# The order of work in a DLRM tower with a compressed interaction network: emb_split, main, and the steps at a turn

## The chip, the cores and the metric

The kernel runs on one core of a Trainium2 chip. The metric is the device time of one execution in microseconds (us); the execution that the profiler took on the chip is told apart from the runs that were only timed. The engines are TensorE (PE, with its weight loads PEld), VectorE (DVE), ScalarE (ACT), GpSimd (POOL) and SyncE (SP), which here only issues DMAs.

## The reference

For 512 rows, 39 embedding tables of 16 columns are looked up by `ids`, which gives e, 512 x 39 x 16. Two layers of pairwise products follow, then a small tower:

```python
for W in (W0, W1):          # x starts as e; B=512, D=16, F=39
    inter = (x[:, :, None, :] * e[:, None, :, :]).reshape(B, last * F, D)
    x = einsum('bid,hi->bhd', inter, W)      # h = 128
    outs.append(x.sum(axis=-1))
h = concatenate([outs, dense_ctx])           # 512 x 272
h = relu(h @ W_top1 + b_top1); h = relu(h @ W_top2 + b_top2); y = h @ W_top3
```

Ten tables have 1000 rows, eight 1250, and 21 have 12,500 or 125,000.

## The kernel before, in words

**Tiles, columns, steps.** The 512 batch rows are 4 tiles of 128. A tile is 4 columns of 32 rows (512 elements with the 16 of D), and a column is 4 steps, so a tile has 16 slots. Everything runs in one software pipeline over steps `n`; for tile t, `steps(t)` goes from n = -5, while slots 11 to 15 of tile t - 1 are still in work (slot n of tile t is slot n + 16 of tile t - 1), to n = 10. Tile 4 (`last`) has no slots of its own: its n from -5 to 5 finish tile 3. Each engine has its own `do_tile` (TensorE L525, ScalarE L771, VectorE L945) and does its instructions strictly in the order that is written there; semaphores tie them together.

**One slot.** `partners` (L428, L441) picks the second factor of the pairs by two matmuls with 0/1 weights into `sel_ps`; VectorE's `multiply` (L884, L893) multiplies it by `base_sb` into `prod`; ScalarE's `products_hi` (L721, copy at L689) rounds it to `prod_hi`; VectorE's `products_lo` (L899, L869) makes the remainder `prod_lo`; `main` (L448) adds six matmuls of 512 columns to x1_ps: for each half a of the slot w0_hi x hi, w0_hi x lo, w0_lo x hi (L460 to L462), all behind one wait for `lo_done`. A column's fourth slot has one matmul (L464). In step n TensorE does partners(n + 3) and main(n), ScalarE products_hi(n + 1), VectorE multiply(n + 2) and products_lo(n + 1).

**A column.** `base_rows(c + 1)` (L414, L418) makes the first factor of the next column in `t_ps`, and ScalarE's `take_base` (L711) copies it to `base_sb`. When a column is summed up, ScalarE's `take_x1` (L731) copies x1_ps to `x1_sb`, `transpose_x1` (L420) turns it through `t_ps`, and `take_x1T` (ScalarE L717, VectorE L912) makes `x1T_hi` and `x1T_lo`. base_rows and transpose_x1 share the one buffer t_ps, in the order of `t_uses` (L81).

**Second layer.** `gram(t, c, g)` (L468 to L481) multiplies a quarter of a column by the block-diagonal `e_diag[c]` into one of the two halves of `gz_ps`; ScalarE's `take_gram` (L735) copies each to `gram_sb`. A tile has 16 of them. `layer2` (L483) multiplies gram_sb by the 39 blocks of w1_sb (L489) in 5 blocks at n = 4 to 8; its first block waits for all 16 grams (L487). `take_z` (L917) brings the result out.

**A tile's embeddings.** `emb_split` holds the high and the low half of the tile's embeddings. It is one buffer. ScalarE's `split_emb` (L691) writes the high, VectorE's (L876) the low half, in three parts whose ends are PART_ENDS = [18, 29, 39] fields (L45). ScalarE waits for the lookups of each part. `transpose_emb` (L399, L410) turns it in four quarters into `embT`, at n = -4 of the tile; SP's `diagonals` (L344) waits for the last low part, writes emb_split to e_dram in 16 DMAs and reads it back into e_diag in 32. For tiles 1 to 3 split_emb runs at n = -5 (`BEGIN`).

**Lookups.** GpSimd issues 114 indirect DMAs (L378), one table and tile at a time, in the order of tiles and, inside one, of fields: 21, 29, 29 and 35 of them. The other small-table fields are found by one-hot matmuls in the prologue: `small_first` for tile 0, `spread_batch`, `hot_batch`, `find_batch` (L579), `pick_batch` (L989, L998) for three batches of eight of the tiles 1 to 3. Tile 1's lookups are fields 10 to 38. The results of batches are kept in gram_sb's memory. `keep_busy` (L631) repeats a matmul whose result is not used.

**Prologue.** VectorE: pick_batch(0), pick_batch(1), w0_lo, pick_batch(2), split_emb(0) (L1068 to L1078). TensorE: find_batch(1), find_batch(2), keep_busy(2, 512), a wait for the picking of all batches, then do_tile(0) with transpose_emb, base_rows(0), partners(0) to (2).

**Tail.** In tile 4 `tower1(m)` (L494) makes the first tower layer for the first 384 rows (columns E), m = 0 to 3 at n = 1 to 4; then layer2(4) whole, tower2, and the last 128 rows in fp32. z_high and z_low split its input, weights_high and weights_low its weights.

## Time and profile before

| | us |
|---|---|
| median of 3 runs | 266.24 (263.86 to 268.88) |
| profiled execution | 266.45 |
| its span, first to last instruction | 264.7 |
| TensorE busy in it | 232.7 |
| VectorE, ScalarE, GpSimd busy | 182.0, 164.2, 126.2 |

The mean granted clock of TensorE over the span is 0.961 of 2.4 GHz. In a timeline row the first number is the start in us from the span's start, the second the time to the end of the last of the xN instructions; in brackets stands how long the engine was idle ahead of it and what ended that. Matmuls overlap, so the distance from start to start is what one costs. Prologue: to about 42.5 us; tile 0: to about 79; then a tile each 47.6 us; the last steps and the tower from about 222.

### The profile page before, as it was taken

Reading aid. Unit: us, or ns where it says so; the run is one execution under the profiler, and the core shown is the slowest. Engines: PE = TensorE matmul, PEld = TensorE weight load, DVE = VectorE, ACT = ScalarE, POOL = GpSimd, SP = SyncE. Lnnn points to the kernel's source line nnn. Section 1 sums busy time; section 2 is a strip of 40 time slices with the busy share of each in tenths; the row PEclk is TensorE's granted clock in tenths of the full one; section 3 lists DMA queues with packets and bytes.
Section 4 is the critical chain, followed back from the end, with each engine's and each line's share of the span. In section 5 each row is a group of like instructions: output and inputs, shape, how many; then the busy total and the mean of one; then the engine's idle time right before and its main releaser. Section 6 shows DMA issues by size and latency. Waiting matters only on the chain.

```text
span 264.7 us, 3671 instructions
## 1 busy us (share of the span) xinstructions
PE 232.7 (88%) x1292; PEld 197.2 (75%) x1292; DVE 182.0 (69%) x210; ACT 164.2 (62%) x239; POOL 126.2 (48%) x118
## 2 busy tenths in 40 slices
PE   1898956967698999999899999998999999779996
PEld 1877653644386878898687889877788998669994
DVE  3486956697885789767779986678988669552200
ACT  5927514354549889624888963487898157789122
POOL 4778777887877787877778885000000000000000
PEclk9997967799779999999999999999999999999999
DMA  6996014222201332221033222002311100000000
GB/s 186 308 374 183 6 23 67 42 38 39 32 5 13 65 47 36 38 37 9 6 56 58 36 40 36 6 0 41 61 25 33 30 16 1 0 2 1 2 0 0
DMA packets 19559, 13.23 MB, mean 50 GB/s; under 512 B 13867, under 2 KB 18379, under 8 KB 19332
## 3 DMA queue, kind: packets, MB, share of 16 engines
q1 hardware_dynamic: 15892, 12.05, 18.5%
q0 software_dynamic: 3648, 0.94, 4.2%
q8 instruction: 10, 0.16, 0.3%
q14 instruction: 9, 0.07, 0.1%
HBM read 10.35 MB, written 2.62 MB: 49 GB/s over the span
## 4 chain that ended last, share of the span: by engine, by line
PE 64%; DVE 15%; ACT 13%; issue 5%; DMA 1%; SPq 0%; DVEq 0%; ACTq 0%
PE gz_ps L489 13%; PE x_ps L460 8%; ACT gram_sb L689 7%; PE x_ps L461 7%; PE x_ps L462 7%; PE sel_ps L441 6%; DVE prod_lo L869 4%; ACT prod_hi L689 3%; PE gz_ps L579 3%; PE gz_ps L479 3%; DVE gram_sb L989 2%; DVE prod L893 2%; PE gz_ps L481 2%; PE gz_ps L480 2%; PE t_ps L424 2%
## 5 line engine op out<-in xcount | busy, mean ns | idle before, releaser
L378 POOL DMA_INDIRECT emb<-tbl_dram,ids_sb x114 | 126.0, 1105 | 37.2 <-issue 34.5
L869 DVE TENSOR_TENSOR prod_lo<-prod,prod_hi 128x1024 fp32r<-128x1024 f32 x48 | 58.6, 1220 | 20.8 <-ACT prod_hi L689 20.8
L689 ACT ACTIVATE prod_hi<-prod 128x1024 fp32r<-128x1024 f32 x64 | 60.4, 948 | 19.5 <-DVE prod L893 17.9
L893 DVE TENSOR_TENSOR prod<-sel_ps,base_sb 128x1024 f32<-128x1024 f32 x48 | 58.5, 1221 | 10.2 <-PE sel_ps L441 8.7
L460 PE MATMUL x_ps<-prod_hi,w_hi 128*128 128x512 f32 x96 | 40.2, 419 | 7.0 <-DVE prod_lo L869 5.4
L689 ACT ACTIVATE gram_sb<-gz_ps 128x320 f32<-128x320 f32 x64 | 42.7, 775 | 4.5 <-PE gz_ps L481 4.4
L461 PE MATMUL x_ps<-prod_lo,w_hi 128*128 128x512 f32 x96 | 39.0, 406 | 0.0
L489 PEld LDWEIGHTS gz_ps<-gram_sb,w_sb 128*128 128x128 f32 x312 | 37.1, 192 | 2.4 <-ACT gram_sb L689 1.4
L462 PE MATMUL x_ps<-prod_hi,w_lo 128*128 128x512 f32 x96 | 38.8, 404 | 0.0
L489 PE MATMUL gz_ps<-gram_sb,w_sb 128*128 128x128 f32 x312 | 37.7, 276 | 0.1
L441 PE MATMUL sel_ps<-embT,sel_r 79*128 79x512 f32 x96 | 32.7, 424 | 2.5 <-DVE prod L893 2.5
L460 PEld LDWEIGHTS x_ps<-prod_hi,w_hi 128*128 128x128 f32 x96 | 18.6, 194 | 14.6 <-DVE prod_lo L869 5.1
L689 ACT ACTIVATE base_sb<-t_ps 128x512 f32<-128x512 f32 x16 | 9.6, 598 | 22.9 <-PE t_ps L418 19.8
L479 PE MATMUL gz_ps<-e_diag,x1T_hi 128*128 128x320 f32 x64 | 21.0, 328 | 1.4 <-DVE x1T_lo L869 1.4
L462 PEld LDWEIGHTS x_ps<-prod_hi,w_lo 128*128 128x128 f32 x96 | 18.8, 195 | 4.4
L461 PEld LDWEIGHTS x_ps<-prod_lo,w_hi 128*128 128x128 f32 x96 | 18.8, 196 | 3.8
L441 PEld LDWEIGHTS sel_ps<-embT,sel_r 79*128 79x128 f32 x96 | 17.0, 200 | 4.6 <-DVE prod L893 3.3
L481 PE MATMUL gz_ps<-e_diag,x1T_lo 128*128 128x320 f32 x64 | 19.9, 311 | 0.0
L480 PE MATMUL gz_ps<-e_diag,x1T_hi 128*128 128x320 f32 x64 | 19.8, 310 | 0.0
L689 ACT ACTIVATE x_sb<-x_ps 128x512 f32<-128x512 f32 x16 | 9.8, 611 | 13.7 <-PE x_ps L464 13.4
L479 PEld LDWEIGHTS gz_ps<-e_diag,x1T_hi 128*128 128x128 f32 x64 | 12.0, 188 | 4.8 <-DVE x1T_lo L869 1.7
L869 DVE TENSOR_TENSOR x1T_lo<-t_ps,x1T_hi 128x512 fp32r<-128x512 f32 x16 | 11.0, 691 | 6.1 <-ACT x1T_hi L689 5.6
(125 smaller groups left out, 299.8 us busy)
## 6 DMA issues: line engine op xcount, KB each, us to landing
e_dram<-emb_split SPq DMA_DIRECT2D x64, 40.0 KB
e_diag<-e_dram SPq DMA_DIRECT2D x128, 20.0 KB
w_sb<-w_dram SPq DMA_DIRECT2D x1, 2496.0 KB, 14.6
emb<-tbl_dram,ids_sb POOLq DMA_INDIRECT x114, 2.7
wt_sb<-wt_dram SPq DMA_DIRECT2D x2, 512.0 KB
gram_sb<-tables_a_dram SPq DMA_DIRECT2D x1, 640.0 KB, 4.2
gram_sb<-tables_b_dram SPq DMA_DIRECT2D x1, 640.0 KB, 6.5
prod<-w0a_dram SPq DMA_DIRECT2D x1, 448.0 KB, 7.1
```

The lines of the kernel that those rows point to most:

```text
L378: pool.indirect_dma_start(emb[:, tile, f * D:(f + 1) * D], None, tables[f], bass.IndirectOffsetOnAxis(ap=ids_sb[:, tile * F + f:tile * F + ...
L441: mm = nc.tensor.matmul(sel_ps[s % 2][:, a, :], selector(1 + 2 * s + a), column(c), start=True, stop=True)
L460: nc.tensor.matmul(x1_ps[:, :], w0_hi[:, k, :], hi, start=(k == 0), stop=False)
L461: nc.tensor.matmul(x1_ps[:, :], w0_hi[:, k, :], lo, start=False, stop=False)
L462: mm = nc.tensor.matmul(x1_ps[:, :], w0_lo[:, k, :], hi, start=False, stop=False)
L479: nc.tensor.matmul(o, x1T_hi[:, c % COLS, g, :], e_hi, start=True, stop=False)
L480: nc.tensor.matmul(o, x1T_hi[:, c % COLS, g, :], e_lo, start=False, stop=False)
L481: nc.tensor.matmul(o, x1T_lo[:, c % COLS, g, :], e_hi, start=False, stop=True).then_inc(g_done, 1)
L489: mm = nc.tensor.matmul(z_ps[:, 0:P], w1_sb[:, j, :], gram_sb[:, j, :], start=(j == 0), stop=(j == F - 1))
L689: return nc.scalar.activation(o, i, ACT.Copy)
L869: return nc.vector.tensor_tensor(o, whole, hi, ALU.subtract)
L893: nc.vector.tensor_tensor(prod[:, s, :, :], sel_ps[s % 2][:, :, :], base, ALU.mult).then_inc(mult_done, 1)
```

## The change

- PART_ENDS is [18, 35, 39] in place of [18, 29, 39].
- split_emb(t + 1), its three parts one by one, runs at n = 8, 9, 10 of tile t, on ScalarE and VectorE, in place of n = -5 of tile t + 1.
- main's high matmuls (hi by w0_hi, hi by w0_lo, for both halves) wait for `hi_done` alone and come first; the two of `lo` follow, behind a wait for `lo_done`.
- At the turn steps (n = 0, 4, 8 of tiles 0 to 3) base_rows(c + 1) and `between` (the grams of n = 0 to 3, the layer2 blocks of n = 4 to 8) come ahead of main. At the other steps they stay behind it.
- Prologue: VectorE does split_emb(0) straight behind pick_batch(1), and w0_lo behind that; pick_batch(2) and its gathers go to steps 6 and 7 of tile 0, find_batch(2) between partners(0, 1) and partners(0, 2); keep_busy(4, 512) in place of keep_busy(2, 512), behind a wait for `apart_done`; dense_high and dense_low at n = 6 and 10 in place of 4 and 5.
- Tail: tower1(0) at n = -1, tower1(1) to (3) at n = 1 to 3 in place of all four at 1 to 4; z_high and z_low at n = 10 of tile 3; weights_high(0) at n = -3, weights_low(0) at n = -2.

```diff
@@ -42,7 +42,7 @@
 WA, WB = SPAN_A * D, SPAN_B * D
-PART_ENDS = [SMALL, SMALL + 11, F]
+PART_ENDS = [SMALL, SMALL + 17, F]
 PARTS = len(PART_ENDS)
@@ -118,6 +118,7 @@
 Z_BEGIN, Z_STEPS = 4, 5
+SPLIT_AT = [8, 9, 10]
 
@@ -452,15 +453,18 @@
                     pe.wait_ge(x1_taken, count(tile, COLS, c))
-                pe.wait_ge(lo_done, count(tile, SLOTS, n + 1))
                 if s < LAST:
+                    pe.wait_ge(hi_done, count(tile, SLOTS, n + 1))
                     for a in range(2):
                         k = 2 * s + a
-                        hi, lo = prod_hi[:, s, a, :], prod_lo[:, s, a, :]
-                        nc.tensor.matmul(x1_ps[:, :], w0_hi[:, k, :], hi, start=(k == 0), stop=False)
-                        nc.tensor.matmul(x1_ps[:, :], w0_hi[:, k, :], lo, start=False, stop=False)
-                        mm = nc.tensor.matmul(x1_ps[:, :], w0_lo[:, k, :], hi, start=False, stop=False)
+                        nc.tensor.matmul(x1_ps[:, :], w0_hi[:, k, :], prod_hi[:, s, a, :], start=(k == 0), stop=False)
+                        nc.tensor.matmul(x1_ps[:, :], w0_lo[:, k, :], prod_hi[:, s, a, :], start=False, stop=False)
+                    pe.wait_ge(lo_done, count(tile, SLOTS, n + 1))
+                    for a in range(2):
+                        mm = nc.tensor.matmul(x1_ps[:, :], w0_hi[:, 2 * s + a, :], prod_lo[:, s, a, :],
+                                              start=False, stop=False)
                 else:
+                    pe.wait_ge(lo_done, count(tile, SLOTS, n + 1))
                     mm = nc.tensor.matmul(x1_ps[:, :], w0_hi[0:LROWS, CHUNKS, :], prod_hi[0:LROWS, s, 0, :],
@@ -470,6 +474,8 @@
                     pe.wait_ge(diag_in[c % COLS], count(tile, 16 * GB, 16 * GB if c >= 0 else 0))
+                if (tile, c, g) == (0, 0, 0):
+                    pe.wait_ge(picked_done, 4 + len(BATCHES))
                 if tile > 0 or g > 1:
@@ -522,6 +528,15 @@
 
+            def between(tile, n):
+
+                if tile > 0 and 0 <= n < 4:
+                    for i in range(2 * n, 2 * n + 2):
+                        gram(tile, i // NG - 2, i % NG)
+                if 0 < tile < TILES and Z_BEGIN <= n < Z_BEGIN + Z_STEPS:
+                    j = n - Z_BEGIN
+                    layer2(tile, j * F // Z_STEPS, (j + 1) * F // Z_STEPS)
+
             def do_tile(tile):
@@ -531,15 +546,23 @@
                     base_rows(tile, 0)
-                    for n in range(3):
+                    for n in range(2):
                         partners(tile, n)
+                    find_batch(2)
+                    partners(tile, 2)
                 for n in steps(tile):
                     c, s = divmod(n, STEPS)
+                    turn = s == 0 and n >= 0 and not last
 
...
                         partners(tile, n + 3)
+                    if turn:
+                        base_rows(tile, c + 1)
+                        between(tile, n)
                     if n < 0 or not last:
                         main(tile, n)
+                    if last and n == -1:
+                        tower1(0)
                     if n == -3 and not last:
@@ -547,22 +570,16 @@
                         base_rows(tile, 0)
-                    if s == 0 and n >= 0 and not last:
-                        base_rows(tile, c + 1)
                     if n in (SLOTS + BEGIN - 1, BEGIN):
...
                             gram(tile, -3, 2 * (n + 3) + g)
-                    if 0 <= n < 4 and not first:
-                        for i in range(2 * n, 2 * n + 2):
-                            gram(tile, i // NG - 2, i % NG)
-                    if last and 1 <= n <= M1 // P:
-                        tower1(n - 1)
-                    if Z_BEGIN <= n < Z_BEGIN + Z_STEPS and not first and not last:
-                        j = n - Z_BEGIN
-                        layer2(tile, j * F // Z_STEPS, (j + 1) * F // Z_STEPS)
+                    if not turn:
+                        between(tile, n)
+                    if last and 1 <= n < M1 // P:
+                        tower1(n)
                     if n == -2:
@@ -624,6 +641,7 @@
                     pe.wait_ge(picked_done, 5)
+                    pe.wait_ge(embT_done, 3)
                 for k, (_, f) in enumerate(BATCHES[i]):
@@ -640,9 +658,9 @@
             find_batch(1)
-            find_batch(2)
-            keep_busy(2, 512)
-            pe.wait_ge(picked_done, 4 + len(BATCHES))
+            pe.wait_ge(apart_done, len(BATCHES))
+            keep_busy(4, 512)
+            pe.wait_ge(picked_done, 4 + len(BATCHES) - 1)
             pe.wait_ge(consts_in, 3 * 16)
@@ -734,6 +752,8 @@
                 act.wait_ge(g_done, count(tile, SLOTS, NG * c + g + 1))
+                if c == -4 and g == 0 and tile == 1:
+                    act.wait_ge(small_done, gathered(TILES - 1))
                 if c == -4 and g == 0 and tile > 1:
@@ -806,14 +826,14 @@
                             take_gram(tile, -4, g)
-                    if n == BEGIN and not last:
-                        split_emb(tile)
-                    if first and n == 4:
+                    if n in SPLIT_AT and tile + 1 < TILES:
+                        split_emb(tile + 1, [SPLIT_AT.index(n)])
+                    if first and n == 6:
                         dense_high()
-                    if last and n == -2:
+                    if tile == TILES - 1 and n == 10:
+                        z_high()
+                    if last and n == -3:
                         weights_high(0)
-                    if last and n == 0:
-                        z_high()
                     if last and 2 <= n < 2 + M1 // P:
@@ -957,19 +977,24 @@
                         products_lo(tile, n + 1)
-                    if n == BEGIN and not last:
-                        split_emb(tile)
+                    if n in SPLIT_AT and tile + 1 < TILES:
+                        split_emb(tile + 1, [SPLIT_AT.index(n)])
+                    if first and n == 6:
+                        pick_batch(2)
+                    if first and n == 7:
+                        gather_batch(2)
                     if n == -1:
...
                         take_z(tile)
-                    if first and n == 5:
+                    if first and n == 10:
                         dense_low()
-                    if last and n == 0:
+                    if tile == TILES - 1 and n == 10:
+                        z_low()
+                    if last and n == -2:
                         weights_low(0)
-                        z_low()
                     if last and 2 <= n < 2 + M1 // P:
@@ -1054,6 +1079,9 @@
                      mask_l[:, BATCH * i:BATCH * i + n, :], n, SPAN_A)
+
+            def gather_batch(i):
+
                 for t, f, k, m in pieces(BATCHES[i]):
@@ -1065,8 +1093,10 @@
             nc.vector.tensor_copy(emb_split[:, :, SPLIT:], marks_sb[:, 2:3].unsqueeze(1).to_broadcast([P, D, 1]))
-            pick_batch(0)
-            pick_batch(1)
+            for i in range(2):
+                pick_batch(i)
+                gather_batch(i)
+            split_emb(0, range(PARTS))
             dve.wait_ge(w0_hi_done, 1)
@@ -1074,8 +1104,6 @@
                      w0_hi[64:96, CHUNKS, :].bitcast(F32)).then_inc(w0_ready, 1)
-            pick_batch(2)
-            split_emb(0)
             for t in range(TILES + 1):
```

## Rows read from the trace of the kernel before

**Rows 1.** The page: busy us (share) xinstructions of each engine.

```profile
PE 232.7 (88%) x1292; PEld 197.2 (75%) x1292; DVE 182.0 (69%) x210; ACT 164.2 (62%) x239; POOL 126.2 (48%) x118
```

**Rows 2.** Windows: stretch, its us, then busy (xinstructions) by engine, clock, DMA.

```profile
42.50:77.00 34.50, 25.54 (x85) 17.11 (x84) 28.67 (x29) 16.57 (x22) 27.18 (x25) 0.85 0.24 37
...
129.03:176.66 47.63, 45.67 (x268) 39.29 (x267) 37.74 (x41) 33.49 (x53) 27.58 (x24) 1.00 0.20 33
```

**Rows 3.** Timeline of tile 2's turn, TensorE, then ScalarE: start us, us, engine, line.

```profile
130.02 0.39 PE L462 MATMUL x_ps<-prod_hi,w_lo 128*128 128x512 f32 x1
...
131.55 1.10 PE L410 MATMUL gz_ps<-ident_sb,emb_split 128*79 128x128 f32 x8 [1.14 <-DVE emb_split L869]
...
132.92 0.64 PE L410 MATMUL gz_ps<-ident_sb,emb_split 128*79 128x128 f32 x4
...
133.81 0.50 PE L460 MATMUL x_ps<-prod_hi,w_hi 128*128 128x512 f32 x1 [0.25 <-DVE prod_lo L869]
...
134.15 0.40 PE L461 MATMUL x_ps<-prod_lo,w_hi 128*128 128x512 f32 x1
...
129.44 1.45 ACT L689 ACTIVATE emb_split<-emb 128x288 fp32r<-128x288 f32 x3
```

**Rows 4.** Timeline of step 0 of tile 2: TensorE, then VectorE.

```profile
141.69 0.50 PE L460 MATMUL x_ps<-prod_hi,w_hi 128*128 128x512 f32 x1 [0.55 <-ACT x_sb L689]
...
141.20 0.69 DVE L869 TENSOR_TENSOR x1T_lo<-t_ps,x1T_hi 128x512 fp32r<-128x512 f32 x1
```

**Rows 5.** Timeline of step 4 of tile 2: TensorE, then ScalarE.

```profile
152.21 0.40 PE L460 MATMUL x_ps<-prod_hi,w_hi 128*128 128x512 f32 x1
...
154.02 1.83 PE L489 MATMUL gz_ps<-gram_sb,w_sb 128*128 128x128 f32 x14
...
151.15 0.65 ACT L689 ACTIVATE x_sb<-x_ps 128x512 f32<-128x512 f32 x1
...
152.62 1.35 ACT L689 ACTIVATE gram_sb<-gz_ps 128x320 f32<-128x320 f32 x2
```

**Rows 6.** Timeline of the prologue and tile 0: VectorE, then TensorE.

```profile
32.46 1.23 DVE L989 TENSOR_TENSOR gram_sb<-gz_ps,gram_sb 128x1024 f32<-128x1024 f32 x1
...
51.08 1.23 DVE L869 TENSOR_TENSOR prod_lo<-prod,prod_hi 128x1024 fp32r<-128x1024 f32 x1 [2.09 <-ACT prod_hi L689]
...
36.37 1.97 PE L410 MATMUL gz_ps<-ident_sb,emb_split 128*79 128x128 f32 x8 [3.51 <-DVE emb_split L869]
```

**Rows 7.** Timeline: lookups on GpSimd, ScalarE's first read behind them, a VectorE subtraction.

```profile
29.37 0.94 POOL L378 DMA_INDIRECT emb<-tbl_dram,ids_sb  x1 [0.31 <-issue]
...
57.67 1.96 POOL L378 DMA_INDIRECT emb<-tbl_dram,ids_sb  x1 [0.30 <-issue]
...
63.69 0.94 POOL L378 DMA_INDIRECT emb<-tbl_dram,ids_sb  x1 [0.30 <-issue]
...
68.80 0.95 POOL L378 DMA_INDIRECT emb<-tbl_dram,ids_sb  x1 [0.30 <-issue]
...
161.87 1.76 POOL L378 DMA_INDIRECT emb<-tbl_dram,ids_sb  x1 [0.30 <-issue]
...
31.82 0.48 ACT L689 ACTIVATE emb_split<-emb 128x160 fp32r<-128x160 f32 x1 [1.79 <-DMA emb<-tbl_dram,ids_sb]
...
57.60 1.22 DVE L869 TENSOR_TENSOR prod_lo<-prod,prod_hi 128x1024 fp32r<-128x1024 f32 x1
```

**Rows 8.** Windows around the fall of the clock in tile 0.

```profile
60.00:69.00 9.00, 5.59 (x21) 3.25 (x19) 7.66 (x9) 4.88 (x7) 6.87 (x8) 1.00 0.25 39
...
69.60:76.30 6.70, 6.01 (x18) 4.35 (x17) 5.07 (x7) 2.68 (x5) 5.48 (x5) 0.51 0.11 14
```

**Rows 9.** Timeline of TensorE: partners(1, 0).

```profile
87.73 0.63 PE L441 MATMUL sel_ps<-embT,sel_r 79*128 79x512 f32 x2
```

**Rows 10.** Timeline of TensorE in the last steps: main(-3), gram(4, -2, 0).

```profile
227.12 0.50 PE L460 MATMUL x_ps<-prod_hi,w_hi 128*128 128x512 f32 x1 [1.44 <-DVE prod_lo L869]
...
234.03 0.41 PE L479 MATMUL gz_ps<-e_diag,x1T_hi 128*128 128x320 f32 x1 [1.42 <-DVE x1T_lo L869]
```

More of the change, by code:

```diff
@@ L689, in copy, with split_emb @@
                 return nc.scalar.activation(o, i, ACT.Copy)
-            def split_emb(tile):
-                for p in range(PARTS):
+            def split_emb(tile, parts):
+                for p in parts:
                     first, end = part(p)
@@ L774, in do_tile @@
                 if first:
-                    split_emb(tile)
+                    split_emb(tile, range(PARTS))
                     take_embT(tile, 0)
@@ L874, in take_embT, with split_emb @@
                 nc.vector.tensor_copy(*embT_quarter(0, q)).then_inc(embT_done, 1)
-            def split_emb(tile, parts=range(PARTS)):
+            def split_emb(tile, parts):
                 for p in parts:
@@ L959, in do_tile @@
                         products_lo(tile, n + 1)
-                    if n == BEGIN and not last:
-                        split_emb(tile)
+                    if n in SPLIT_AT and tile + 1 < TILES:
[4 more added lines that the diff above has]
+                        gather_batch(2)
                     if n == -1:
```

## The prediction

> **What bounds the kernel now.** I read the page's busy times first. TensorE is busy 232.7 us of a 264.7 us span [rows 1], so at most 32 us can be won by order alone, as no matmul is removed. The profiled execution took 266.45 us, 1.75 us more than its span; the median of the runs shown is 266.24 us, so a sum made on the span can be read against either.
>
> The view by windows says where those 32 us lie. In a steady tile TensorE is busy 45.67 of 47.63 us and VectorE 37.74 [rows 2]: TensorE-bound, with 2.0 us idle. From the first multiply of tile 0 to the last step before tile 1's turn TensorE has 25.54 of 34.50 and VectorE 28.67 [rows 2]: bound by VectorE and by what VectorE waits for. So the questions are what becomes of the prologue and tile 0, of the few holes in a steady tile, and of the tail. I follow TensorE's own timeline for the steady holes, and take as the marker of a tile the moment when `partners(tile, 0)` starts on TensorE: 87.73 in tile 1 [rows 9].
>
> **Tile turn (emb_split at steps 8, 9, 10 in place of -5).** Today the transposes of the new tile wait for emb_split's low half and start at 131.55 after 1.14 us idle. Then main(-3) starts at 133.81, 0.46 us later than the transposes' 0.43 us behind 132.92 would allow, since it waits for prod_lo [rows 3]. With the halves made three to five steps earlier the transposes follow main(-4), whose last matmul starts at 130.02, at about 130.27, which is 1.28 us sooner [rows 3], and the second wait goes too, as ScalarE no longer has 1.45 us of emb_split ahead of products_hi, and the high matmuls go ahead of the low ones. Main(-3)'s four high matmuls cover 0.93 us (start to start 0.23 us [rows 3]). Per turn 1.28 + 0.46 = 1.74 us gained. Turn 1 is in the tile-0 term below, so two turns count: **-3.5 us**. What is moved costs ScalarE 1.45 us [rows 3] and VectorE nearly as much, in the steps 8 to 10, where both have room (VectorE idle 9.9 us in a tile [rows 2]). SP's stores and the diagonal loads behind them start that much sooner, and collide with nothing there: the loads wait for g_done.
>
> **Turn steps: base_rows and `between` ahead of main.** At n = 0 base_rows(1) may only overwrite t_ps when x1T_lo of column -2 is out of it, and that ends at 141.20 + 0.69 = 141.89 [rows 4]. Today main(0) goes first and starts at 141.69, on x1_taken [rows 4]. New start about 141.95: 0.26 us lost, in tiles 1 to 3: **+0.8 us**. The chain behind it (base_sb, multiply(0), the low half, x1T_lo) hangs on base_rows(0), so it moves with TensorE and the loss stays.
>
> At n = 4 `between` is the first block of layer2, and that waits for all 16 grams of the last tile. ScalarE takes the last two after x1_sb (151.15, released by main(3)) and a prod_hi: the pair runs 152.62 to 153.97, and layer2 starts at 154.02 [rows 5]. Today main(4), from 152.21, and base_rows(2) stand ahead of it, 1.40 + 0.23 us, and nearly all the wait is hidden. Without main(4) base_rows(2) starts at 152.21, TensorE is ready at 152.44 and stands until 154.02. Today's hole there is about 0.18 us, the new one 1.58: 1.4 us lost, times three tiles, **+4.2 us**. Main(4) then comes behind layer2, and nothing later had a hole to give this back. Bounds: 0 if ScalarE gets there earlier by as much, 1.6 us a tile (main(4) and the hole) if later by a little; I take the trace's own 1.4, as x1_sb hangs on TensorE's main(3).
>
> At n = 8 nothing waits. In tile 0, base_rows ahead of main matters more: ScalarE sat for it, and VectorE behind that for 2.09 us at the first column (51.08 [rows 6]) and for 1.8 and 1.6 at the next two. This shortens tile 0 alone.
>
> **High matmuls ahead of low ones.** The number of matmuls and weight loads is the same. In a steady tile all lows are there before they are wanted, so I cost it at nothing; a wait that is already met shows no gap today (start to start stays 0.23). It adds 12 waits a tile, 48 in all. A matmul behind a wait that did stop it has its successor 0.34 us behind it instead of 0.23 [rows 3], so the bounds are 0 and 48 x 0.11 = 5.3 us. I take 0.
>
> **Prologue and tile 0.** VectorE now does pick_batch(2) at 32.46 and then emb_split, and the transposes start at 36.37 [rows 6]. Without pick and w0_lo ahead, emb_split's low halves start at 31.3 but the last one waits for ScalarE, which waits for the last lookup: its issue on GpSimd began at 29.37 and ScalarE's read at 31.82 [rows 7], 2.45 us later. With only four fields in the last part (64 columns in place of 160) I get low halves done at 32.7, transposes at 32.8, 3.6 us sooner. keep_busy(4) reaches 32.1, so TensorE's clock probably stays up and the chain to the first multiply takes 3.9 us instead of 6.2: first multiply at about 36.7 instead of 42.5. w0_lo fits in VectorE's wait for the transposes. find_batch(2) (2.05 us on TensorE) stands while VectorE multiplies.
>
> From there VectorE has today's 28.67 us [rows 2], less dense_low (1.36), plus pick and gather of batch 2 (2.5) and the three low halves (1.3), 31.1 us, and about 1.5 us of holes instead of 5.8. It ends step 10 at 36.7 + 31.1 + 1.5 = 69.3 instead of 77.
>
> But step 9 takes the fields 18 to 34 of tile 1 and step 10 the last four, and **those rows must have arrived**. GpSimd issues all lookups in one row with no regard to the rest: the 17th field of the middle part at 63.69, the last of tile 1 at 68.80 [rows 7]. Plus 2.45: 66.15 and 71.25. Both ScalarE and VectorE stand in order behind these waits: products_hi(12) and the grams on ScalarE, dense_low and multiply(13) on VectorE. So what the prologue gained is swallowed: last low half at 71.8, dense_low to 73.2, multiply(13) 73.2 to 74.4, then partners(15), main(12) at 74.75, low by 75.6.
>
> TensorE from there has partners(15), main(12), 16 transposes, main(13): 0.23 + 1.4 + 1.75 + 1.4 = 4.8 us at full clock. It was busy only some 1.5 of the 6.5 us before, though. Between 60 and 69 it was busy 5.59 of 9, and right behind that the clock fell: 0.51 granted from 69.6 to 76.3 [rows 8], which is 1.2 instead of 2.4 GHz. I expect the same stretch of 6 to 7 us here, and in it half the work: some 3 us more. Marker of tile 1: 74.5 + 4.8 + 3 = 82.3 instead of 87.73. **-5.4 us**. The Trainium skill (TensorE: Matmul & The Clock Gate, "HAM oscillation — how this bites in real kernels") says that a wait for data leaves the next stretch cold, and prices it at half the throttled time; by that 6.7 us cost 3.35, and the sum would be 0.35 us worse.
>
> The lookups' issues are 0.95 us long, 1.25 from start to start, but some last up to 1.96, as the one at 57.67; it started inside VectorE's prod_lo of 57.60 and ended 0.8 us behind its end [rows 7]. More such subtractions fall into tile 0 now, so the landing may come 1.5 us later, or as much sooner. The Trainium skill (GPSIMD Engine Reference, "1. Specifications") says that GpSimd shares its SBUF interfaces with VectorE, with contention at instructions with two SBUF inputs, as prod_lo is. The trace agrees.
>
> For tile 3 the last issue begins at 161.87 and lasts 1.76 [rows 7]: about 165.2. Behind it ScalarE has 0.2 us of emb_split and 1.05 of products_hi, so main(-4) of that turn can't start before about 166.6. Today it starts 1.4 us before 130.27 plus a tile's 47.63, at 176.5. So this binds only from a gain of 9.9 us on; by the sums here the gain is 3.8 us there (5.4 + 1.74 - 2 x 1.66).
>
> **Tail.** The wait for prod_lo ahead of 227.12 (1.44 us idle) becomes one for prod_hi, ready 1.3 us sooner; the lows must still wait for their input: 0.9 us gained, the high matmuls' length. The 1.42 us ahead of 234.03 (for x1T_lo) is filled by tower1(0) [rows 10], seven matmuls of 384 columns, 0.175 us apart as 384 / 512 of 0.23 says, 1.23 us long; its inputs are made in tile 3 and at -3, -2. So 1.2 us. tower1(3) still covers ScalarE's last grams. **-2.1 us**.
>
> **Sum:** -5.4 - 3.5 + 4.2 + 0.8 - 2.1 = -6.0 us. Span 258.7, and with 1.75 around it **260.4 us** (2.3% under 266.45).
>
> **Rivals.**
> 1. The clock does not fall behind the wait for lookups, or layer2's hole isn't there. The first gives 3 us more, 257.4; the second 4.2 us more, 256.2; both 253.2 (the lookups of tile 3 then nearly bind). For the clock: it held from 49 to 69 with TensorE busy little more than half of the time. Against: it fell at 69.6 after less idleness than I expect. For layer2's hole there is only the chance that ScalarE's order loosens; x1_sb's dependence speaks against it.
> 2. Slower: each of the 48 new waits inside main breaks the stream of weight loads, though met. From 6.0 / 48 = 0.125 us a wait it eats the gain, and at a whole matmul (0.23 us, 11 us in all) the time is 271.5. For it: 0.11 us behind a wait that stopped [rows 3]. Against: the waits ahead of partners and grams, met, leave no gap.
> 3. The halves in truth don't come sooner in tile 1, as the lookups land later: half of GpSimd's remaining issues of that tile stretched from 0.95 to 1.9 would land the last at about 76, and the gain of the tile-0 term is 0.7 instead of 5.4: 265.1.
> 4. GpSimd's rule above, other way: with VectorE waiting on the lookups, it doesn't stretch them, and they land up to 1.5 us sooner: 258.9.
>
> **Chances.** My forecast, within 258 to 263: 0.45. Rival 1: 0.30. Rival 2: 0.08, slower than before in three quarters of it and by more than 2% in half. Rival 3: 0.10. Rival 4: 0.07. The range reaches 254.5 to 264.5. About 2% is what a measurement can tell here, that is 260.9 and 271.6 on the median. The forecast's own share lies a little under half below 260.9; with rivals 1 and 4 this gives faster 0.57 (0.20 + 0.30 + 0.07), slower 0.04, same 0.39.
>
> **What would show it.** Right: emb_split of tile 1 on ScalarE waits at its last parts for the lookups' DMA, at about 66 and 71; GpSimd's issues stand where they were; the transposes of tiles 2 and 3 have no idle ahead of them; layer2's first block has some 1.5 us of idle ahead, released by gram_sb, three times; the clock is near 0.5 for some 6 us from about 72 on; a steady tile is as long as before, 47.5 us. Wrong: main's high to low matmuls 0.3 us apart; a steady tile of under 46.5 us; the marker of tile 1 above 85 or below 80; a tail, from the last marker on, that is not 2 us shorter.

## The result, and the profile after

The changed kernel takes 263.07 us (median of 20 runs, 262.24 to 264.31), the kernel before on the same chips 266.39 (20 runs, 263.47 to 269.99): a ratio of 0.992, 95% interval 0.9892 to 0.9948. It is faster, clear of the noise, by 3.3 us on these medians. The ratio uses fast executions alone (8 of the kernel before's 20 lie 1.8% or more above its fastest and are left out), and by it the gain is 0.8%, about 2.1 us. I forecast 6.0 us, 260.4 us: the time lies inside the range, but the gain is between a third and little more than half of what I had summed up.

The profiled execution has a span of 261.4 us. Busy times on its page, to be held against [rows 1]:

```profile
PE 231.2 (88%) x1296; PEld 196.8 (75%) x1296; DVE 182.3 (70%) x210; ACT 163.2 (62%) x239; POOL 126.3 (48%) x118
```

TensorE's work is the same but for 1.5 us, so its idle time fell from 32.0 to 30.2 us only. The chain of waits that ended last has a new member, the lookups on GpSimd, with 21% of the span:

```profile
PE 46%; POOL 21%; ACT 11%; issue 11%; DVE 8%; DMA 2%; DVEq 0%; ACTq 0%
...
POOL emb L379 21%; PE gz_ps L495 14%; ACT gram_sb L707 5%; PE x_ps L464 5%; PE x_ps L460 5%; PE x_ps L461 5%; ACT prod_hi L707 3%; PE sel_ps L442 3%; DVE prod_lo L889 3%; DVE prod L913 3%; PE gz_ps L485 2%; ACT embT L707 2%; PE gz_ps L487 2%; PE gz_ps L486 2%; PE t_ps L425 2%
```

Where the 3.3 us of span come from is seen by the marker, the start of partners(t, 0) on TensorE in tiles 1 to 3. Before it was at 87.73 [rows 9], 135.30 and 182.94. After:

```profile
84.54 0.63 PE L442 MATMUL sel_ps<-embT,sel_r 79*128 79x512 f32 x2
...
132.56 0.63 PE L442 MATMUL sel_ps<-embT,sel_r 79*128 79x512 f32 x2
...
180.48 0.63 PE L442 MATMUL sel_ps<-embT,sel_r 79*128 79x512 f32 x2
```

| stretch | before | after | gained | forecast |
|---|---|---|---|---|
| start to partners(1, 0) | 87.73 | 84.54 | 3.2 | 5.4 |
| two tiles, to partners(3, 0) | 95.21 | 95.94 | -0.7 | +0.2 |
| from there to the end | 81.76 | 80.92 | 0.8 | 0.4 |

The table accounts for the 3.3 us between the two profiled executions: 2.2 us are missing in tile 0 and 0.9 in the steady tiles, and 0.4 came more in the tail. The executions of the kernel before that the ratio counts are spread from 263.47 to 266.89, and the profiled one (266.45) is near the upper end. That is why the ratio gives 1.2 us less; which stretch differs in a shorter execution is not shown.

**Tile 0.** ScalarE's timeline, emb_split of tile 1 (the number in brackets is the idle time ahead, and what ended it):

```profile
59.95 0.70 ACT L707 ACTIVATE emb_split<-emb 128x288 fp32r<-128x288 f32 x1
...
69.78 0.66 ACT L707 ACTIVATE emb_split<-emb 128x272 fp32r<-128x272 f32 x1 [6.31 <-DMA emb<-tbl_dram,ids_sb]
...
74.77 0.31 ACT L707 ACTIVATE emb_split<-emb 128x64 fp32r<-128x64 f32 x1 [3.81 <-DMA emb<-tbl_dram,ids_sb]
```

The first part doesn't wait, the other two wait 6.3 and 3.8 us for the lookups. That is the mechanism of the forecast, at 69.8 and 74.8 instead of 66.2 and 71.3. GpSimd's timeline shows why. The rows that answer to 63.69 and 68.80 [rows 7] are the last two of GpSimd, and the three ahead of them are long ones; below them are VectorE's subtractions of the same time:

```profile
58.23 1.92 POOL L379 DMA_INDIRECT emb<-tbl_dram,ids_sb  x1 [0.31 <-issue]
...
61.70 1.90 POOL L379 DMA_INDIRECT emb<-tbl_dram,ids_sb  x1 [0.30 <-issue]
...
63.90 2.00 POOL L379 DMA_INDIRECT emb<-tbl_dram,ids_sb  x1 [0.31 <-issue]
...
67.45 0.95 POOL L379 DMA_INDIRECT emb<-tbl_dram,ids_sb  x1 [0.30 <-issue]
...
72.45 0.94 POOL L379 DMA_INDIRECT emb<-tbl_dram,ids_sb  x1 [0.30 <-issue]
...
58.11 1.22 DVE L889 TENSOR_TENSOR prod_lo<-prod,prod_hi 128x1024 fp32r<-128x1024 f32 x1
...
61.56 1.22 DVE L889 TENSOR_TENSOR prod_lo<-prod,prod_hi 128x1024 fp32r<-128x1024 f32 x1
...
63.86 1.22 DVE L889 TENSOR_TENSOR prod_lo<-prod,prod_hi 128x1024 fp32r<-128x1024 f32 x1
```

Each of the three lookups starts 0.04 to 0.14 us after the start of a prod_lo and ends 0.8 us after its end. They are not all of the 3.8 us by which 67.45 is later than 63.69. The first of them is the 41st lookup, and the 41st stood here before:

```profile
55.94 1.42 POOL L378 DMA_INDIRECT emb<-tbl_dram,ids_sb  x1 [0.30 <-issue]
```

So the row was 2.3 us late already at 58.23, from six long lookups between 40.55 and 52.76 (1.40 to 1.97 us each), where the kernel before had one (47.25, 1.97 us); the five from there to 66.20 add 1.5 us more than the same five did before.

What it means for TensorE, with the granted clock (second number from the end but one) by windows:

```profile
66.00:76.00 10.00, 3.76 (x15) 2.44 (x13) 3.89 (x6) 2.41 (x5) 7.56 (x8) 0.75 0.09 16
...
76.00:84.50 8.50, 7.82 (x35) 6.86 (x36) 6.08 (x7) 6.43 (x12) 6.78 (x6) 0.69 0.37 58
```

TensorE is busy 3.8 of 10 us in the wait, and behind it works at 0.69 of the full clock.

**Turn.** The hole ahead of the transposes (131.55 in [rows 3]) and the one ahead of main(-3) (133.81) are gone:

```profile
129.39 1.04 PE L411 MATMUL gz_ps<-ident_sb,emb_split 128*79 128x128 f32 x8
...
130.70 0.64 PE L411 MATMUL gz_ps<-ident_sb,emb_split 128*79 128x128 f32 x4
```

A new small hole of 0.46 us has come ahead of gram(-4, 2) at the turn to tile 2, and one of 0.40 at the turn to tile 3. I read its cause from the order: ScalarE takes the first grams behind products_hi(12), and the emb_split work in steps 8 to 10 makes that late:

```profile
126.63 0.42 PE L485 MATMUL gz_ps<-e_diag,x1T_hi 128*128 128x320 f32 x1 [0.46 <-ACT gram_sb L707]
```

**Turn steps.** base_rows(1) now waits for x1T_lo where main(0) waited 0.55 us [rows 4], and layer2's first block for ScalarE's last grams, against 154.02 in [rows 5]. Both stand in all three tiles, within 0.01 us:

```profile
139.20 0.50 PE L419 MATMUL t_ps<-embT,sel_r 79*128 79x512 f32 x1 [0.79 <-DVE x1T_lo L889]
...
151.41 1.83 PE L495 MATMUL gz_ps<-gram_sb,w_sb 128*128 128x128 f32 x14 [1.34 <-ACT gram_sb L707]
```

**Tail.** What answers to [rows 10]: the idle of 1.44 us ahead of main(-3) is 0.20 us, that of 1.42 ahead of gram(4, -2, 0) is 0.20:

```profile
224.84 0.50 PE L460 MATMUL x_ps<-prod_hi,w_hi 128*128 128x512 f32 x1 [0.20 <-ACT prod_hi L707]
...
232.11 0.42 PE L485 MATMUL gz_ps<-e_diag,x1T_hi 128*128 128x320 f32 x1 [0.20 <-DVE x1T_lo L889]
```

### The profile page after: what moved, and what is told of

The parts are those of the page before. It is cut to its first block, busy times and chain, and to the rows that moved or that the text cites. A ratio compares the mean times of both kernels' runs of the same rounds, so it can differ in the third digit from the quotient of the medians.

```text
span 261.4 us, 3680 instructions
## 1 busy us (share of the span) xinstructions
PE 231.2 (88%) x1296; PEld 196.8 (75%) x1296; DVE 182.3 (70%) x210; ACT 163.2 (62%) x239; POOL 126.3 (48%) x118
## 4 chain that ended last, share of the span: by engine, by line
PE 46%; POOL 21%; ACT 11%; issue 11%; DVE 8%; DMA 2%; DVEq 0%; ACTq 0%
POOL emb L379 21%; PE gz_ps L495 14%; ACT gram_sb L707 5%; PE x_ps L464 5%; PE x_ps L460 5%; PE x_ps L461 5%; ACT prod_hi L707 3%; PE sel_ps L442 3%; DVE prod_lo L889 3%; DVE prod L913 3%; PE gz_ps L485 2%; ACT embT L707 2%; PE gz_ps L487 2%; PE gz_ps L486 2%; PE t_ps L425 2%
## 5 line engine op out<-in xcount | busy, mean ns | idle before, releaser
L464 PE MATMUL x_ps<-prod_lo,w_hi 128*128 128x512 f32 x96 | 30.7, 401 | 0.1
L485 PE MATMUL gz_ps<-e_diag,x1T_hi 128*128 128x320 f32 x64 | 21.5, 336 | 3.2 <-ACT gram_sb L707 3.0
L442 PEld LDWEIGHTS sel_ps<-embT,sel_r 79*128 79x128 f32 x96 | 16.3, 196 | 8.2 <-issue 5.1
L464 PEld LDWEIGHTS x_ps<-prod_lo,w_hi 128*128 128x128 f32 x96 | 18.5, 194 | 4.7 <-DVE prod_lo L889 0.5
L486 PE MATMUL gz_ps<-e_diag,x1T_hi 128*128 128x320 f32 x64 | 20.2, 315 | 0.0
L707 ACT ACTIVATE x1T_hi<-t_ps 128x512 fp32r<-128x512 f32 x16 | 9.8, 611 | 12.3 <-PE t_ps L425 12.1
```

The lines of the kernel that those rows point to most:

```text
L442: mm = nc.tensor.matmul(sel_ps[s % 2][:, a, :], selector(1 + 2 * s + a), column(c), start=True, stop=True)
L464: mm = nc.tensor.matmul(x1_ps[:, :], w0_hi[:, 2 * s + a, :], prod_lo[:, s, a, :], start=False, stop=False)
L485: nc.tensor.matmul(o, x1T_hi[:, c % COLS, g, :], e_hi, start=True, stop=False)
L486: nc.tensor.matmul(o, x1T_hi[:, c % COLS, g, :], e_lo, start=False, stop=False)
L707: return nc.scalar.activation(o, i, ACT.Copy)
```

## The experiments

Each starts from the changed kernel; the first eight make one edit. Times are medians of the kernel's runs, ratios stand against the kernel before on the same chip, and the changed kernel's 263.1 us and 0.992 are what each is held against. The changed kernel was not run again beside them. Differences of under 1 us are near what these runs resolve, and where the medians and the ratios tell different things, I say so.

**Layer2's first block behind main again**

```diff
                     if turn:
                         base_rows(tile, c + 1)
-                        between(tile, n)
+                        if n != Z_BEGIN:
+                            between(tile, n)
...
-                    if not turn:
+                    if not turn or n == Z_BEGIN:
                         between(tile, n)
```

> The changed kernel, with one edit: at n = 4 the first block of layer2 goes behind main(4) again; base_rows(2) stays ahead. Theory: layer2's hole of 1.34 us ahead of gz_ps, three times in the changed kernel's profile, closes to under 0.2 us each, a steady tile falls from 48.0 to about 46.8 us, and the time from 263.1 to about 259.5 us (3.6 us, ratio to before 0.974). Rival (the hole moves: ScalarE or VectorE, not TensorE, sets the pace of the steps behind it): the hole goes but main or partners wait behind it, a steady tile stays at 47.8 to 48.0, the time at 263.

Measured: 259.47 us, ratio 0.9758 (0.9694 to 0.9822). The markers are at 85.07, 131.72 and 178.28, so a tile takes 46.65 and 46.56 us. The block now starts with no hole worth the name:

```profile
103.99 1.83 PE L495 MATMUL gz_ps<-gram_sb,w_sb 128*128 128x128 f32 x14
```

The theory holds, with its size. This one edit was worth more than the whole change brought.

**The low halves of three slots read PSUM.** In tile 0, slots 8 to 10, `subtract(prod_lo, prod, gz_pair)` in place of `subtract(prod_lo, prod, prod_hi)`. The kernel leaves out these three true low halves, so its result is not the reference's; the instructions and their order are the same.

> The changed kernel, but VectorE's subtractions for slots 8, 9 and 10 of tile 0 take gz_ps (PSUM) in place of prod_hi (SBUF) as their second input; so the low halves of three slots hold other numbers. Theory (a lookup on GpSimd that starts inside a VectorE instruction with two SBUF inputs stands until that ends): the three lookups of 1.9 to 2.0 us at 58.2, 61.7 and 63.9 take 0.95 or little more, the last row of tile 1 lands 2 to 3 us sooner, at about 72 in place of 74.8, partners(1, 0) starts at 82 to 82.5 in place of 84.5, the time falls to about 261. Rival (the long lookups have to do with DMA traffic or their own tables): the same issues stay at 1.9 us, nothing moves.

Measured: 260.53 us, ratio 0.9808 (0.9746 to 0.9871). VectorE's instructions are as long as before (1.21 us); the lookups beside them are not:

```profile
60.39 1.21 DVE L889 TENSOR_TENSOR prod_lo<-prod,gz_ps 128x1024 fp32r<-128x1024 f32 x1
...
60.52 0.95 POOL L379 DMA_INDIRECT emb<-tbl_dram,ids_sb  x1 [0.30 <-issue]
...
63.84 1.21 DVE L889 TENSOR_TENSOR prod_lo<-prod,gz_ps 128x1024 fp32r<-128x1024 f32 x1
...
64.27 0.94 POOL L379 DMA_INDIRECT emb<-tbl_dram,ids_sb  x1 [0.30 <-issue]
```

All 14 lookups from 56.77 to 73.02 are 0.94 or 0.95 us long. The last row of tile 1 is there at 72.81 in place of 74.77, though this execution was 2.3 us late at its first multiply (39.84 against 37.56), and the marker is at 82.48. Three of them, 60.52, 64.27 and 66.78, start inside the changed subtractions. So it is the second SBUF input of VectorE that holds a lookup up, and the rival (DMA traffic, or the tables) falls.

**TensorE kept at work in the wait**

```diff
+                    if first and n == 10:
+                        pe.wait_ge(picked_done, 4 + len(BATCHES))
+                        stay_warm(gz_ps[0], 22)
+                    if tile == 1 and n == BEGIN:
+                        pe.wait_ge(t_free, t_count(0, ("xT", 1)))
+                        stay_warm(t_ps, 10)
```

`stay_warm` repeats a matmul of w0_hi by itself, whose result is overwritten.

> The changed kernel, with 22 matmuls of w0_hi by itself into gz_ps ahead of the grams of step 10 of tile 0, and 10 into t_ps at step -5 of tile 1; their results are overwritten. TensorE has work in the wait for the lookups. Theory: the granted clock stays at 1 between 67 and 84, so the work from 76.7 to partners(1, 0) runs at full speed: that marker at 82 to 82.7 in place of 84.54, the time about 2 us less, 261. Rival (the stretch behind the wait is set by ScalarE's grams, products_hi and embT, not by TensorE's clock): clock at 1, the marker under 0.7 us sooner, the time the same within 0.7 us.

Measured: 261.94 us, ratio 0.9873 (0.9812 to 0.9935), the marker at 82.45. The same windows as above:

```profile
66.00:76.00 10.00, 10.00 (x48) 8.38 (x47) 4.46 (x7) 3.01 (x6) 7.56 (x9) 1.00 0.12 19
...
76.00:84.50 8.50, 8.50 (x50) 7.23 (x49) 7.05 (x8) 7.46 (x14) 6.98 (x6) 1.00 0.39 60
```

The clock stays at 1 and the marker comes 2.1 us sooner, of which 0.6 is an earlier landing in this execution (emb_split's last part at 74.19). So the low clock cost about 1.5 us; the forecast had 3. By the median it is 1.1 us, and the intervals of the two ratios overlap; the marker and the clock are what shows it.

**The prologue's order undone** (find_batch(2), pick_batch(2) and w0_lo ahead of split_emb(0) as before, keep_busy(2, 512)).

> The changed kernel with the prologue's order as it was: find_batch(2), pick_batch(2), its gathers and w0_lo ahead of split_emb(0), keep_busy(2, 512). Theory (tile 1's lookups cap tile 0, so what the prologue gained is swallowed): first multiply back at 42 to 43 in place of 37.6, but tile 0 then arrives at step 9 at about 69, when the rows are there, waits only for the last four, and partners(1, 0) stays at 84 to 85; the time within 0.8 us of the changed kernel's 263.1. It may even be less, since TensorE's clock has less idle time to fall in. Rival (the prologue's 5 us go through to the end): marker at 88 to 90, time about 267.

Measured: 262.07 us, ratio 0.9871 (0.981 to 0.9932). The first multiply is at 42.30, nearly 5 us later, and the marker at 83.36, 1.2 us sooner. ScalarE's waits show where the 5 us went:

```profile
66.52 0.68 ACT L704 ACTIVATE emb_split<-emb 128x272 fp32r<-128x272 f32 x1 [0.65 <-DMA emb<-tbl_dram,ids_sb]
...
72.94 0.31 ACT L704 ACTIVATE emb_split<-emb 128x64 fp32r<-128x64 f32 x1 [5.22 <-DMA emb<-tbl_dram,ids_sb]
```

It waits 0.65 us for the middle part instead of 6.31. The prologue's gain is swallowed whole, and here the last rows landed 1.8 us sooner than with it (72.94 against 74.77). The marker and the median (1.0 us less) both came a little under the theory's bounds of 84 and 262.3; the ratios' intervals overlap, so no gain from undoing it is shown.

**Main's order as before** (all six matmuls behind lo_done).

> The changed kernel with main's six matmuls in their order before, all behind lo_done. Theory (the second wait costs nothing and the earlier start helps only where prod_lo is late): about 0.9 us at the last tile's step -3, 0.2 to 0.5 in each of two turns and a little in tile 0, so the time is 1 to 2.5 us more, 264 to 265.5. Rival (each of the 48 met waits costs 0.1 us or more): the time falls by 3 us or more, to 260 or less.

Measured: 265.27 us, ratio 0.9984 (0.995 to 1.0019), 2.2 us more by the median and 1.7 by the ratio. In the profiled executions the difference is 1.8 us: the two tiles take 96.63 instead of 95.94 us and the stretch from partners(3, 0) to the end 81.79 instead of 80.92, and partners(1, 0) is 0.24 later. The order is worth that, and whatever the new waits cost is smaller.

**The tail's order as before** (tower1(0) to (3) at n = 1 to 4, z_high, z_low and the weights' halves where they were).

> The changed kernel with the tail's order as before: all of tower1 at n = 1 to 4 of tile 4, z_high, z_low and weights_low(0) at n = 0, weights_high(0) at -2. The high-first order of main stays. Theory (tower1(0) fills the 1.42 us in which TensorE waited for x1T_lo, and the rest of the moves costs and brings nothing): the hole is back ahead of gram(4, -2, 0), and the time is 1.0 to 1.6 us more, 264.1 to 264.7. Rival (all of the tail's gain is main's high-first order): the time within 0.4 us of 263.1.

Measured: 264.74 us, ratio 0.994 (0.9909 to 0.9971), 1.7 us more, and the hole is back:

```profile
232.55 0.41 PE L485 MATMUL gz_ps<-e_diag,x1T_hi 128*128 128x320 f32 x1 [1.42 <-DVE x1T_lo L887]
```

From partners(3, 0) to the end it takes 82.26 instead of 80.92 us: 1.3 us, little more than the 1.2 us of the hole's difference. The rest of the 1.7 lies ahead of that stretch (partners(1, 0) at 85.11), which the edit doesn't touch, and by the ratio the whole is 0.5 us; the size is taken from the trace.

**The turn order in tile 0 alone**

```diff
-                    turn = s == 0 and n >= 0 and not last
+                    turn = s == 0 and n >= 0 and first
...
+                    if s == 0 and n >= 0 and not first and not last:
+                        base_rows(tile, c + 1)
```

> The changed kernel with base_rows and between ahead of main only in tile 0; in tiles 1 to 3 behind main as before. Theory: as the run with layer2 behind main (3.6 us less), and the hole of 0.8 us ahead of base_rows(1) becomes one of 0.55 ahead of main(0), 0.25 us in three tiles: time 258.5 to 259.3, a steady tile at 46.5 us. Rival (base_rows early helps ScalarE and VectorE in the steady tiles too): time above 260.

Measured: 259.63 us, ratio 0.9778 (0.9733 to 0.9823): 3.4 us less, short of the expected 4. Tile 1 takes 46.52 us, as expected, but tile 2 takes 49.31 in the profiled execution, which is the longest of the six (261.54). ScalarE waits again, for tile 3's lookups:

```profile
171.26 0.31 ACT L709 ACTIVATE emb_split<-emb 128x64 fp32r<-128x64 f32 x1 [3.62 <-DMA emb<-tbl_dram,ids_sb]
```

The last lookup, first in this run and then in the changed kernel:

```profile
168.96 0.95 POOL L379 DMA_INDIRECT emb<-tbl_dram,ids_sb  x1 [0.30 <-issue]
```

```profile
162.66 0.96 POOL L379 DMA_INDIRECT emb<-tbl_dram,ids_sb  x1 [0.30 <-issue]
```

It is issued 6.3 us later: all that the 114 lookups take over 0.945 us each adds up to 24.7 us here and to 18.5 there. So it isn't only that the tiles run ahead of the lookups; in this execution the lookups fell behind as well.

**Tile 1's later parts later.** Of tile 1's emb_split the second part at -5 and the third at -4, ahead of embT:

```diff
+def splits(tile, n):
+    if tile == 0:
+        return [(1, [0])] if n == 8 else []
+    if tile == 1 and n in (BEGIN, BEGIN + 1):
+        return [(1, [n - BEGIN + 1])]
+    return [(tile + 1, [SPLIT_AT.index(n)])] if n in SPLIT_AT and tile + 1 < TILES else []
...
```

> The changed kernel, but of tile 1's emb_split the second part is made at step -5 of tile 1 and the third at -4, straight ahead of embT, instead of at steps 9 and 10 of tile 0; the first stays at 8, and tiles 2 and 3 stay at 8, 9, 10. Theory (what costs in tile 0 is not that the rows land late, but that ScalarE and VectorE stand in order behind the wait with work that needs none of them): steps 9 to -4 run on while the lookups come, ScalarE's waits fall from 6.3 and 3.8 us to under 3 in sum, the transposes start at 76 to 77.5 instead of 81.4, partners(1, 0) at 79.5 to 82 instead of 84.54, time 259 to 261. Rival (the last landing alone sets the marker, 74.8 plus 9.7 us): the marker stays within 1 us and the time at 263.

Measured: 260.21 us, ratio 0.9805 (0.976 to 0.9849), the transposes from 76.53 and the marker at 81.71. ScalarE's idle time for lookups falls from 10.1 to 4.4 us, not under 3 as expected. The last part is read at 75.88, 1.1 us later than in the changed kernel, and still the marker comes 2.8 us sooner. So the landing alone doesn't set the marker: what stood in order behind the wait did.

**Both together**: tile 1's parts later, and the turn order in tile 0 alone.

> Both edits at once: tile 1's later parts at -5 and -4, and the turn order only in tile 0. Theory (they act at different places and add up): 3 us and 4 us, time 255 to 257, ratio to before 0.957 to 0.965. Rival (tile 3's lookups, the last issued at 162.7, take over as the limit once the kernel is 4 to 7 us ahead there): ScalarE waits 1 us or more for them at step 10 of tile 2, and the sum is 2 us or more short: 258 or more.

Measured: 260.85 us, ratio 0.9828 (0.9758 to 0.9897): no better than either alone. The rival is right. The last lookups of tile 3 hold ScalarE 5.2 us, and TensorE 3.58 us behind it:

```profile
169.48 0.31 ACT L718 ACTIVATE emb_split<-emb 128x64 fp32r<-128x64 f32 x1 [5.24 <-DMA emb<-tbl_dram,ids_sb]
...
171.40 0.63 PE L494 MATMUL gz_ps<-e_diag,x1T_hi 128*128 128x320 f32 x1 [3.58 <-ACT gram_sb L718]
```

**Tile 3's parts later**, at steps 8 and 10 of tile 2 and -5 of tile 3, first with the turn order in tile 0 alone, then with tile 1's parts too, then with 18 matmuls into t_ps ahead of tile 1's transposes.

> As the run with the turn order only in tile 0, and in addition tile 3's emb_split parts at steps 8 and 10 of tile 2 and at -5 of tile 3. Theory (with the hole of layer2 gone, the last lookups of tile 3 are a second limit: ScalarE waited 3.6 us for them at step 10): what stood behind that wait now runs on, the hole of 3.6 us ahead of gz_ps in tile 3's first steps falls under 1.5 us, time 257 to 258.5. Rival (the transposes behind still wait for the same landing): the wait moves from the grams to the transposes, the time stays at 259 to 260.

> Tile 1's later parts at -5 and -4, tile 3's at 8, 10 and -5, the turn order only in tile 0. Theory: the gain of tile 1's parts, which the lookups of tile 3 took back in the run with both edits, comes through in part: time 256 to 258.5. Rival (GpSimd's row of lookups ends when it ends, at 165 to 171, and all that is ahead of it waits there): 258.5 to 260.5, TensorE's idle ahead of tile 3's transposes 2 us or more.

> The same with 18 matmuls of w0_hi by itself into t_ps at step -4 of tile 1, ahead of the transposes, where TensorE waits for the lookups; their result is not used. Theory (TensorE's clock falls in that wait and costs 2 us behind it): partners(1, 0) 2 us sooner than in the run without, at about 79.5; the time less by what tile 3's lookups leave of it, 0 to 2 us. Rival (the matmuls delay the transposes): the marker the same or later.

Measured: 258.12 us (ratio 0.9722, 0.967 to 0.9774), 255.82 us (0.9621, 0.9576 to 0.9667) and 255.49 us (0.9599, 0.9543 to 0.9655). The first theory holds (the hole ahead of gz_ps is gone), and the second too, 0.2 us under the range that it gave. In both, with tile 3's parts at 8, 10 and -5, the turn to tile 3 also lacks the small hole of 0.40 to 0.46 us ahead of gram(-4, 2), and tile 2 takes 46.00 us, where tile 1, with its hole of 0.48, takes 46.48 and 46.53. In the third the transposes' clock is full and partners(1, 0) starts at 80.08 instead of 82.04, as expected, but by the median little of it is left. In the profiled execution lookups take it back, tile 2's (ScalarE waits 2.48 us at 119.11) and then tile 3's. The windows are of the second kernel, then of the third; the rows below are of the third:

```profile
76.00:82.00 6.00, 6.00 (x22) 5.47 (x23) 1.23 (x2) 3.31 (x5) 4.59 (x5) 0.50 0.34 51
```

```profile
76.00:82.00 6.00, 5.16 (x33) 4.68 (x34) 2.29 (x4) 4.32 (x9) 4.56 (x5) 1.00 0.27 43
```

```profile
165.32 0.69 ACT L731 ACTIVATE emb_split<-emb 128x272 fp32r<-128x272 f32 x1 [2.47 <-DMA emb<-tbl_dram,ids_sb]
...
171.22 0.31 ACT L731 ACTIVATE emb_split<-emb 128x64 fp32r<-128x64 f32 x1 [1.45 <-DMA emb<-tbl_dram,ids_sb]
```

The last two kernels beat the changed one by 7.3 and 7.6 us and the one before by some 4%. On the profiles' pages, GpSimd has 22% of the chain that ended last in the second kernel and 51% in the third, which points to its row of 114 lookups as the next bound; no run with a shorter row shows it.

## Why the prediction was right or wrong

**Right in mechanism, and near in size.** The holes at the turn went, 1.28 us ahead of the transposes and the one ahead of main(-3). Layer2's hole came, 1.34 us of idle three times (forecast 1.58, with 0.18 before), and taking it away gave 3.6 us against the forecast 4.2. base_rows(1) cost 0.25 us a tile as worked out. The 48 new waits cost nothing (rival 2 falls: hi to lo 0.23 us apart at 128.69 and 128.92, and main's old order is 2.2 us slower). The prologue's gain came (first multiply at 37.56, forecast 36.7) and was swallowed by the lookups. The tail gave 2.4 us against 2.1: with the turn order in tile 0 alone, so without tile 3's own loss, the stretch from partners(3, 0) on takes 79.33 us instead of 81.76 before.

**The step that failed is the landing of tile 1's lookups**, "the 17th field of the middle part at 63.69, the last of tile 1 at 68.80". I took the trace's own issue times over, as if GpSimd's row had "no regard to the rest", and put what VectorE does to it into the range and rival 3 with 0.10. In the changed kernel the same issues stand at 67.45 and 72.45, 3.8 and 3.7 us later, and the rows were there about 3.5 us later. The run with PSUM as second input shows that VectorE's own subtractions do it: without three of the meetings the last rows came 2.0 us sooner. That the other six, from 40.55 to 52.76, do the same is read from their rows and not from a run. So the term of the prologue and tile 0 was -3.2 us in place of -5.4. The clock in it, taken at 3 us, cost 1.5; had I had both right, the term would have been 5.4 - 3.5 + 1.5 = 3.4. That the time still fell inside the range is owed to its width. The same step spoiled the bound for tile 3, "only from a gain of 9.9 us on": it was worked out from an issue at 161.87, but with the turn order in tile 0 alone, at a gain of some 4 us at partners(2, 0), the last issue stood at 168.96 and bound. And the wait was put ahead of main(-4), while it stands at step 10, ahead of the grams.

**Two smaller misses.** The clock had fallen at 58 already (0.50 from 58 to 60) and not only from 72 on, as TensorE had stood 1.9 us for VectorE there. And at the turn a new hole of 0.46 us ahead of gram(-4, 2) wasn't in the sum: I had counted emb_split at steps 8 to 10 as free, by idle time over the whole tile, where ScalarE's order at that place was what counted. It stands at two turns, 0.46 and 0.40 us, about the 0.9 us missing in the two tiles, and where tile 3's parts were moved the hole went and the tile was 0.5 us shorter. That the two agree is in part luck, as layer2's hole was 0.24 us a tile smaller than forecast.

**Rival 1** falls: both the low clock and layer2's hole were there. Its case against the clock's fall had TensorE at "little more than half" from 49 to 69; by the trace before it was busy 13.81 of those 20 us. **Rival 3** named the right mechanism, and less of it came than it priced. **Rival 4** falls, as the rows landed later and not sooner.

## What to carry to other kernels

An engine that runs its own row of work, as lookups on GpSimd, is a clock against which every other engine's gain is measured: ask for each wait on it how much sooner it may come before it binds, and check whether what you speed up slows that row down. It did so twice here, in tile 0 and, with the tiles shorter, at tile 3. Where instructions stand strictly in order, put a wait for data as late as the work behind it allows; sooner isn't better, it only moves the wait ahead of work that needs none of it. And what is moved ahead of a long group of matmuls loses it as cover: look up what the moved step waits for, and what of the time between was that group.

## What the runs showed of the hardware

A lookup's issue on GpSimd takes 0.94 us by itself and up to 2.0 when it starts inside a VectorE instruction that reads two SBUF operands: it ends when its own 0.94 us are over or 0.82 us after that instruction's end, whichever is later. In the changed kernel's trace 42 of the 114 start inside such an instruction, all 25 over 1.3 us among them. For 39 of the 42 this sum gives the end within 0.1 us; the other three start within 0.03 us of the instruction's start and take 0.94 us. So a lookup that starts late in the instruction is held only a little, as this pair, where it starts 0.82 us in:

```profile
129.71 1.23 DVE L889 TENSOR_TENSOR prod_lo<-prod,prod_hi 128x1024 fp32r<-128x1024 f32 x1 [0.41 <-ACT prod_hi L707]
...
130.53 1.23 POOL L379 DMA_INDIRECT emb<-tbl_dram,ids_sb  x1 [0.30 <-issue]
```

With one operand in PSUM a VectorE instruction of the same kind and length doesn't hold it up: 34 start inside one, and none of them takes over 0.95 us. The run with PSUM as second input agrees for the subtraction itself.

The Trainium skill (GPSIMD Engine Reference, "8. Key points") names VectorE instructions with two SBUF inputs among those that contend with GpSimd; the runs agree, and give its size here: three such meetings were worth some 2 us of landing and 2.5 us of time.
